# Local attention layers: 64x64 tiles for scores and masks, a full stationary for turning the maxima, and a new order of VectorE's sine additions

**Profiler page.** The page is one execution under the profiler, slowest core; times in us unless marked ns, Lnnn a source line. Parts: engine busy times, 40 slices in busy tenths (PEclk is TensorE's granted clock), DMA queues, the critical chain, the costliest instruction groups (busy, mean ns, idle before and its releaser), DMA issues. The chain is left out here.

```text
span 5868.5 us, 157891 instructions
## 1 busy us (share of the span) xinstructions
PE 5444.8 (93%) x59490; PEld 3916.8 (67%) x59490; DVE 4284.4 (73%) x6500; ACT 4035.5 (69%) x7192; POOL 2737.1 (47%) x2483
## 2 busy tenths in 40 slices
PE   8997986899999999999998899899999999999998
PEld 3334442677777777777776333677777777777776
DVE  7876654777777777777775886777777777777775
ACT  5783654677777776777775677677777776777775
POOL 1101100566556666556663110666555656556663
PEclk8996998899999999999999899899999999999999
DMA  0000000100000000000000000100000000000000
GB/s 13 2 2 5 2 3 8 36 17 16 20 14 19 17 16 21 16 17 16 17 20 10 5 2 2 36 17 16 20 14 20 15 16 22 15 17 17 17 19 18
DMA packets 128852, 87.40 MB, mean 15 GB/s; under 512 B 33332, under 2 KB 121936, under 8 KB 128056
## 3 DMA queue, kind: packets, MB, share of 16 engines
q1 hardware_dynamic: 128056, 76.74, 4.6%
HBM read 68.96 MB, written 1.05 MB: 12 GB/s over the span
## 5 line engine op out<-in xcount | busy, mean ns | idle before, releaser
L1737 POOL TENSOR_TENSOR cross<-raw,tab_b 128x512 f32<-128x512 f32 x768 | 997.7, 1324 | 364.4 <-ACT raw L1603 361.6
L737 DVE TENSOR_REDUCE arena<-PS 128x1 f32<-128x512 f32 (+3 forms) x1408 | 828.6, 647 | 217.3 <-PE PS L550 134.2
L1743 POOL CAST kT_b<-kT 128x512 bf16<-128x512 f32 x384 | 253.2, 659 | 1250.1 <-ACT kT L1659 1250.1
L688 ACT ACTIVATE arena<-PS 128x1024 f32<-128x1024 f32 (+1 forms) x704 | 669.0, 968 | 200.1 <-PE PS L573 124.7
L1828 DVE TENSOR_TENSOR rot<-PS,tab_a 128x512 f32<-128x512 f32 x768 | 523.6, 687 | 350.9 <-PE PS L1453 194.1
L1603 ACT COPY raw<-PS 128x512 f32<-128x512 f32 x768 | 447.3, 591 | 352.4 <-PE PS L1453 306.0
L1857 DVE TENSOR_TENSOR oT<-PS,rec_den 128x384 f32<-128x384 f32 (+1 forms) x576 | 299.4, 520 | 457.0 <-ACT rec_den L1637 455.0
L1844 DVE TENSOR_TENSOR rot<-rot,cross 128x1024 f32<-128x1024 f32 x384 | 608.5, 1585 | 15.2 <-POOL cross L1737 15.2
L1408 PE MATMUL PS<-qT,kT 64*128 64x96 f32 x8448 | 613.9, 283 | 0.0
L1851 DVE TENSOR_TENSOR rot<-rot,inv_norm 128x1024 f32<-128x1024 f32 x384 | 583.2, 1519 | 14.2 <-ACT inv_norm L1619 3.7
L1629 ACT ACTIVATE PT<-PS 128x768 f32<-128x768 f32 (+1 forms) x576 | 438.7, 762 | 175.5 <-PE PS L1408 170.7
(11 more groups left out here) (260 smaller groups left out, 13012.4 us busy)
## 6 DMA issues: line engine op xcount, KB each, us to landing
w_qk<-in_w_pairs SPq DMA_DIRECT2D x196, 128.0 KB, 2.1
w_v<-in_w_pairs SPq DMA_DIRECT2D x100, 128.0 KB, 2.2
w_o<-in_w_out_pairs SPq DMA_DIRECT2D x192, 64.0 KB, 1.9
xs<-staged SPq DMA_DIRECT2D x24, 224.0 KB, 2.6
w<-in_L_ffn_W SPq DMA_DIRECT2D x12, 341.0 KB
q_parts<-max_rows SPq DMA_DIRECT2D x192, 2.0 KB
V<-in_c_E SPq DMA_DIRECT2D x2, 896.0 KB, 7.7
w<-in_L_ffn_W SPq DMA_DIRECT2D x24, 64.0 KB
```

Of the source, the lines that this page charges most:

```text
L688: nc.scalar.activation(PT[u % 6].rearrange("p (a n) -> p a n", a=2)[:, :, first_q:512], PS[:, 2 * (u % 2):2 * (u % 2) + 2, first_q:512], A ...
L737: nc.vector.tensor_reduce(maxima[:, 2 * m + h, qt, kh:kh + 1], bank[:, 0:keys_of(qt, kh)], AX.X, ALU.max).then_inc(bank_free, 1)
L1737: nc.gpsimd.tensor_tensor(dst[:, :, :, o:o + 32], src[:, :, :, other:other + 32], tab[:, :, o:o + 32].unsqueeze(2).broadcast_to([128, 8, 2 ...
```

**Starting point.**

| | before |
|---|---|
| time, median of 3 | 5864.9 us (5859.68 to 5867.44) |
| the profiled execution's own time | 5870.52 us |
| its span | 5868.5 us |
| TensorE busy, matmuls (PE) | 5444.8 us, 93% |
| TensorE busy, weight loads (PEld, over the matmuls) | 3916.8 us, 67% |
| VectorE (DVE) | 4284.4 us, 73% |
| ScalarE (ACT) | 4035.5 us, 69% |
| GpSimd (POOL) | 2737.1 us, 47% |
| mean granted TensorE clock | 0.957 of full speed |

**Task.**

```
def attn_layer(x, Wqkv, qs, ksc, Wo):
    q, k, v = split(x @ Wqkv)                       # 16 heads of 64
    q = l2norm(q) * qs;  k = l2norm(k) * ksc
    q = q * cos * scale + rotate_half(q) * sin * scale
    k = k * cos * inv + rotate_half(k) * sin * inv
    return local_attention(q, k, v) @ Wo

def local_attention(q, k, v):                        # windows of 32, each sees itself and the one before
    sim = where(mask, -big, einsum('bhwie,bhwje->bhwij', q, k2) * 8)
    return einsum('bhwij,bhwje->bhwie', softmax(sim), v2)

for i in range(6):
    x = attn_layer(shift_tokens(x), ...) + x
    x = ffn_layer(shift_tokens(x), ...) + x
```

**Modification.**

- Scores: each product of 128 keys with 96 queries becomes two products of 64 keys, in 64x64 tiles.
- Masks of the maxima: each of the two products of the full array becomes two in 64x64 tiles. A second copy of the mask, its halves of partitions exchanged, is loaded and cast for it, as part of the setup of the layers.
- Turning the maxima: the stationary grows from 32 columns, put at columns 96 to 127, to 128 columns of which 96 to 107 hold the maxima; the result covers 128 partitions instead of 32.
- VectorE: the first addition of the sine parts comes behind the sum of x in slot 0, the second ahead of the first quotients.

```
@@ buffers
-        block_mask = own("block_mask", [128, 7, KB], BF16)
+        half_mask = [own(f"half_mask{m}", [128, 7, KB], BF16) for m in range(2)]
-        max_parts = [own(f"max_parts{g}", [128, 32], BF16) for g in range(2)]
+        max_parts = [own(f"max_parts{g}", [128, 128], BF16) for g in range(2)]
@@ SyncE
-                sp.dma_start(st_mask, I["c_blocks"]).then_inc(loaded, 16)
+                sp.dma_start(st_own, I["c_blocks"]).then_inc(loaded, 16)
+                for u in range(2):
+                    sp.dma_start(st_other[64 * u:64 * u + 64, :], I["c_blocks"][64 - 64 * u:128 - 64 * u, :]).then_inc(loaded, 16)
@@ TensorE, maximum
-                    for h in range(2):
-                        nc.tensor.matmul(banks[h][:, 0:KB * n], ident_b[:, :], block_mask[:, g:g + n, :], start=True, stop=True)
+                    if not isinstance(l, int):
+                        pe.sem_inc(passed, 1)
+                    for u in range(2):
+                        for h in range(2):
+                            rows = slice(64 * h, 64 * h + 64)
+                            nc.tensor.matmul(banks[h][64 * u:64 * u + 64, 0:KB * n], ident_b[rows, rows], half_mask[int(u != h)][rows, g:g + n, :],
+                                             start=True, stop=True, tile_position=(64 * h, 64 * u), skip_group_check=True)
@@ TensorE, scores
-                        for h in range(2):
-                            last = nc.tensor.matmul(PS[:, 4 + h, QC * i:QC * i + QC], kT[par][64 * h:64 * h + 64, QC * c:QC * c + 128],
-                                                    qT[par][64 * h:64 * h + 64, QC * c:QC * c + QC], start=False, stop=True,
-                                                    tile_position=(64 * h, 0), skip_group_check=True)
+                        for w in range(2):
+                            for h in range(2):
+                                key = QC * c + 64 * w
+                                last = nc.tensor.matmul(PS[64 * w:64 * w + 64, 4 + h, QC * i:QC * i + QC], kT[par][64 * h:64 * h + 64, key:key + 64],
+                                                        qT[par][64 * h:64 * h + 64, QC * c:QC * c + QC], start=False, stop=True,
+                                                        tile_position=(64 * h, 64 * w), skip_group_check=True)
@@ TensorE, max_rows
-                        last = nc.tensor.matmul(PS[96:128, 4, QC * g:QC * g + QC].rearrange("p (u n) -> p u n", u=2), max_parts[g][:, :],
-                                                ident_b[:, :].rearrange("p (u n) -> p u n", u=2)[:, :, 0:48], start=True, stop=True,
-                                                tile_position=(0, 96))
+                        last = nc.tensor.matmul(PS[:, 4, QC * g:QC * g + QC].rearrange("p (u n) -> p u n", u=2), max_parts[g][:, :],
+                                                ident_b[:, :].rearrange("p (u n) -> p u n", u=2)[:, :, 0:48], start=True, stop=True)
@@ VectorE, maxima
-                    found = max_parts[g][:, 0:12].rearrange("p (h c) -> p h c", h=2)[:, :, 0:n]
+                    found = max_parts[g][:, 96:108].rearrange("p (h c) -> p h c", h=2)[:, :, 0:n]
@@ VectorE, position
                         by_cosine(l, b, p, 3)
-                        add_sine(l, b, p, 0)
                     late(l, b, p, 0)
                     late(l, b, p, 5)
                     if a:
+                        add_sine(l, b, p, 0)
                         normalise(l, b, p, 0)
                         norms(l, b, p, 1)
                     late(l, b, p, 1)
+                    if a:
+                        add_sine(l, b, p, 1)
                     if bb:
                         quotients(r, 0, (p + 1) % 2)
                     if a:
-                        add_sine(l, b, p, 1)
                         normalise(l, b, p, 1)
```

More of the change, by code:

```diff
@@ L1173, in window_layers @@
         floors = own("floors", [128, 2])
-        st_E, st_mask = (V[m][:, :, :].rearrange("p c n -> p (c n)")[:, 0:n] for m, n in ((0, 14 * 128), (1, 7 * KB)))
+        st_E, st_masks = (V[m][:, :, :].rearrange("p c n -> p (c n)")[:, 0:n] for m, n in ((0, 14 * 128), (1, 2 * 7 * KB)))
+        st_own, st_other = st_masks[:, 0:7 * KB], st_masks[:, 7 * KB:2 * 7 * KB]
         normed_tok = gated[0][:, :].rearrange("p (t c) -> p t c", t=BT)
@@ L1422, in second_batch @@
                     pe.wait_ge(zeroed, ZEROED)
-                    pe.wait_ge(consts_made, 4)
+                    pe.wait_ge(consts_made, 5)
                 def values(r, s, pair):
@@ L1480, in keep_warm @@
                     for _ in range(n):
-                        nc.tensor.matmul(PS[:, 4, 0:480], ident_b[:, :], block_mask[:, 0:6, :], start=True, stop=True)
+                        nc.tensor.matmul(PS[:, 4, 0:480], ident_b[:, :], half_mask[0][:, 0:6, :], start=True, stop=True)
                 def late(l, b, p, slot):
@@ L1654, in late @@
                             if isinstance(l, int) and l == 0 and (b, p, f) == (0, 0, 0):
-                                act.wait_ge(consts_made, 4)
+                                act.wait_ge(consts_made, 5)
                             n = min(2, CHUNKS - 2 * f)
@@ L1808, in _ @@
                     nc.gpsimd.tensor_copy(R[0:QC, g, :], ident_b[0:QC, 0:QC]).then_inc(consts_made, 1)
-                pool.wait_ge(loaded, 32)
+                pool.wait_ge(loaded, 64)
                 nc.gpsimd.tensor_copy(E[:, :, :].rearrange("p e n -> p (e n)"), st_E).then_inc(consts_made, 1)
-                nc.gpsimd.tensor_copy(block_mask[:, :, :].rearrange("p c n -> p (c n)"), st_mask).then_inc(consts_made, 1)
+                for mask, staged_mask in zip(half_mask, (st_own, st_other)):
+                    nc.gpsimd.tensor_copy(mask[:, :, :].rearrange("p c n -> p (c n)"), staged_mask).then_inc(consts_made, 1)
                 pool.wait_ge(bases_in, 32)
```

**Effect.** The edit saved 3.2% of the run time.

| | before | after |
|---|---|---|
| time, median of 4 | 5865.4 us (5859.68 to 5867.44) | 5676.5 us (5671.64 to 5683.63) |
| the profiled execution's own time | 5870.52 us | 5674.6 us |
| its span | 5868.5 us | 5672.5 us |
| TensorE busy, matmuls | 5444.8 us | 5156.9 us |
| TensorE not busy (span less busy) | 423.7 us | 515.6 us |

The ratio is 0.968, 95% interval 0.9664 to 0.9697: 189 us less. TensorE's busy time fell by 287.9 us, and its idle time rose by 91.9 us.

A forecast was written before the change was run, and what follows sets the result against it. TensorE was taken to set the pace of the local layers, busy 386.0 of 400 us. Savings of 129 + 92 + 19 = 240 us, less about 30 us of waits, left 210 us: 5655 us, range 5570 to 5765.

The forecast's parts named there:

- Scores: Score products: 16896 instructions of 64x64 at 28.7 ns, half a values one, take 485 us instead of 613.9; 129 saved.
- Masks: Masks before the maxima: four quadrant products take about half the time; 0.24 us saved in 384 groups, 92 us.
- Turning: Turning the maxima: with one tile shape about 0.1 us saved in each of 192 positions, 19 us.
- What comes back: TensorE's waits for VectorE's cosine products and ScalarE's exponentials: about 30 us of the 240 saved is lost again.
- VectorE's order: VectorE's sine additions: second moves into waiting for the quotients' denominators, first waits for a Y sum; counted as nothing.
- The other side: Score products: two fp32 tiles on the same rows take turns, 50 ns each, about 5985 us; chance of slower 0.06.

**Why the prediction was right on the time, and which steps missed.**

The forecast was 5655 us, in a range of 5570 to 5765; the kernel took 5676.5 us, 189 us less than before instead of 210.

**The main cause.** TensorE set the pace of the local layers, busy 386 of 400 us, and the change made its stream shorter: its busy time fell from 5444.8 to 5156.9 us. The largest part is the scores. With only the scores put back into 64x128 tiles the kernel took 5759.1 us, 82.6 us more. With only the masks put back into the full array it took 5722.7 us, 46.2 more; with only VectorE's old order 5703.1 us, 26.6 more; with only the narrow turning 5687.5 us, 11 more, within the uncertainty. These add to 166 of the 189 us. The other 23 us were not pinned to a part; taking one part back also takes back waits that the others made, which may be where they lie.

**Scores: the size was right, and half of the reason was not known.** The forecast took half of the pace of the values, 28.7 ns for an instruction, and a saving of 129 us; measured were 28.7 ns and 129.7 us (613.9 to 484.2). Why a 64x128 instruction had cost 73 ns was left open. With half the moving columns the 64x128 form still took 592.7 us, so its weight loads set its pace. In 64x64 tiles half the columns brought 484.2 down to 371.9 us, so there the columns set it. From the loads of single steps: 16 loads of 128 columns in 0.97 us, the last of them 0.19 long, follow one another every 52 ns, which in two tiles is 104 ns for a tile. In the run with half the columns, 32 loads of 64 columns took 0.56 us, the last about 0.13 long: one every 14 ns, in four tiles about 55 ns for a tile. So half the stationary columns need about half the time in a tile, and that is short enough to lie under a product of 96 columns, for which 20.9 ns in four tiles (32 products in 0.89 us, the last 0.24 long) make 84 ns. The values, with the same 96 columns in two tiles, come to the same 83 ns for a tile (16 products in 0.88 us, the last 0.26 long: one every 42 ns). So half of their pace was a sound guess for four tiles, and the 104 ns of the loads are why the old scores were slower than the values. The Trainium skill, on its page "TensorEngine Tiling (Array Packing)", Key Properties, says that different tiles can execute weight loads and matmuls in parallel. The trace agrees for the quadrants: 18 ns from load to load, where one load lasts 133 ns.

**Masks: right in TensorE's time, too large in the kernel's.** The forecast was 92 us. Taken back alone they cost TensorE 93.7 us of busy time, and the kernel only 46.2. Of what came back, 8 us are the longer wait for VectorE's cosine products (46.7 to 54.8 us). Another part is a new wait of the next weight loads for VectorE to take the maxima, 26.0 us in 93 waits, some of it under products that still run. In one group the first maximum came 0.19 us after the first mask instead of 0.44. The two full products had started 0.17 us apart (0.51 us for both, 0.34 for one), and the four quadrant products of the same 400 columns run side by side, 0.36 us for all of them; so about 0.17 of the 0.25 us is the sharing of the array, and the rest, by this estimate 0.08 us, goes with the change of tile shape between masks and maxima that is gone. The same section of that page of the Trainium skill says that a change of the tiling mode drains TensorE. The trace agrees: around the turning of the maxima, too, 0.40 us between two full-array products became 0.20 without a change of shape.

**Turning: right in kind, and of no weight.** The forecast was 19 us. With 0.1 us for each of 192 positions that was half of what TensorE gained: 0.40 us became 0.20, and its busy time shows 34.7 us. The kernel gained 11 us, which the measurement hardly tells from nothing. In part that is because TensorE then stood ahead of the products with the table E: their weight loads waited 39.0 us in 122 waits for the rows that ScalarE copies from the turned maxima, against 2.8 us in 7 with the narrow turning.

**What comes back: the step that failed.** The forecast gave 30 us back as waits for VectorE's cosine products and ScalarE's exponentials. These two came out near that: the first grew by 12 us (42.4 to 54.8), the second by 15 (3.9 to 18.7, though it was 4 to 10 us in the profiles of the changed kernel's variants). But TensorE's idle time rose by 91.9 us, three times the forecast, because other waits were put at nothing. The largest growth was that of the values, which waited for VectorE's quotients 4.8 us before and 60.6 after. That both engines were busy three quarters of the time did not show it; VectorE's work stands in a fixed order, and the quotients come in the middle of it. The new waits behind the masks and the turning, told above, come on top: TensorE's idle time ahead of the products with the table E rose from 7.5 to 21.2 us, and that ahead of the projections from 57.3 to 79.0. Shorter became above all the wait for the rotated rows (47.0 to 20.4). With the changed kernel and half the score columns the wait for the quotients grew to 126.5 us, and of 91.8 us of TensorE's time only 36 reached the end, in one execution: this looks like the next limit.

**VectorE's order: counted as nothing, worth 26.6 us.** The forecast said that the second addition would fill time spent waiting for the quotients' denominators. It did not: that wait was 344.4 us with the old order and 369.0 with the new. What the new order does is to let the rotated rows come earlier and the quotients later. TensorE's wait for the rows fell from 62.9 to 20.4 us, and its wait for the quotients rose from 18.2 to 60.6. The sum of idle time did not fall (499.8 us with the old order, 515.6 with the new); TensorE's busy time did, by 44.5 us. With the old order TensorE ran longer at the lower of its two clocks: the clock that was not granted adds up to 20.9 us more in one profile of each, and the mean clock was 0.954 to 0.956 in five executions against 0.957 to 0.961 in four. Among those four a clock lower by 0.004 went with 12 us, so the clock is, as an estimate, about half of the gain. That is likely and not shown by an experiment, and the other half is open.

**The errors partly cancel.** TensorE's busy time fell by 287.9 us where 240 were forecast, 48 more, and 91.9 us came back as idle time where 30 were forecast, 62 more. That the time is off by only 21 us is therefore partly luck. With the old order TensorE's busy time had fallen by 243.4 us (5444.8 to 5201.4), nearly the 240 forecast, and the time by 162 us, not 210: too little was taken off for waits. The order then gave 27 us that the forecast had not counted.

**The other side did not come.** The rival price was that two fp32 tiles on the same rows take turns, 50 ns an instruction and about 5985 us. An instruction took 28.7 ns of the group's busy time, and within a step the four quadrants' products follow one another every 20.9 ns, so they do not.

**What to carry to other kernels.**

In a tiled product compare, for one tile, the time of its weight load with that of its moving columns, and try half the columns: a pace that does not move shows that the loads set it, and narrower tiles then help even with twice the instructions. When the busiest engine is 96% busy and loses a twentieth of its busy time, as here, take more off for waits than its present ones suggest. Look at the fixed order of the next engine for what it would make late, and behind each stretch that gets shorter for what the next instruction needs from another engine. An order of work can be a gain although the sum of the waits does not fall, so try it by itself.

**What the runs showed of the hardware.**

- In 64x128 tiles, fp32 products of 48 and of 96 columns cost nearly the same, 70 and 73 ns, with 128 stationary columns loaded for each.
- VectorE's additions of 1024 columns took 1560 ns in the mean with the old order and 1458 with the new, and GpSimd's casts of the queries 1105 and 676 ns, those of the keys 675 and 910 ns, for the same operations, with nothing changed but the order of VectorE's additions. That the two engines slow one another is likely from this; which pairs of operations do was not isolated.
- At the end of a batch in the changed kernel, TensorE was busy 0.65 of 3 us; then the granted clock fell to 0.5, its lower level, and stayed there through 3 us of full work. The columns are start and end in us, length, busy us (and count) of TensorE's matmuls, its weight loads, VectorE, ScalarE and GpSimd, then the granted clock, DMA share and GB/s:

```profile
2052.00:2055.00 3.00, 0.65 (x6) 0.41 (x4) 1.93 (x3) 2.40 (x5) 0.89 (x2) 0.99 0.05 11
2055.00:2058.00 3.00, 1.65 (x7) 1.66 (x8) 1.23 (x1) 0.00 (x0) 0.84 (x2) 0.50 0.05 16
2058.00:2061.00 3.00, 3.00 (x22) 2.24 (x21) 1.38 (x2) 1.17 (x2) 2.73 (x2) 0.50 0.01 3
2061.00:2064.00 3.00, 2.73 (x64) 2.02 (x63) 1.89 (x4) 2.05 (x4) 1.85 (x2) 0.87 0.00 0
```
